# A graph network kernel: a shared degree loop, moved gathers, and reordered steps in two message passes

### What does this kernel compute?

```python
# first network, h = relu(layernorm(x)); every layer:
deg  = segment_sum(concat(w, 2.0 for every node), concat(dst, nodes))
dinv = where(deg > 0, rsqrt(deg), 0)
norm = dinv[src] * w * dinv[dst]
h    = segment_sum(norm[:, None] * (h @ W)[src], dst) + b      # relu between layers
# second network, h = relu(layernorm(x)):
e   = concat([h[src] @ Ws.T, edge_attr @ Ws.T, h[dst] @ Ws.T], axis=1) @ Wa.T
msg = einsum('ei,eio->eo', h[src], W_rel[edge_type]) * e
out = x + segment_sum(msg, dst)
```

### What was edited?

- Relation pass (last pass): in each PE step the order of the three parts is turned round: the matrices of step t-1 are selected first, then the types of step t are turned, then the messages of step t-3 are summed. DVE finishes a pair of blocks from step t-4 in place of t-3.
- Degree loop: the ring of one-hot buffers and of sums grows from 2 to 4. ACT makes the one-hot of every fourth batch, by 12 activations with Abs, one for each slot, and one with Relu over all 1500 columns, after it has emptied the first batch of the same four.
- Setup: ten scalings of the mean and five column masks are folded into the operation behind each of them.
- First layer: PE, ACT and DVE carry the last stages one step earlier, the dense product is ahead of the turn in the step, and the gathers of two of the three edge lists move from its start to the degree loop.
- The pass that ends the first network waits for the 11 gathers of a group in two pieces. The semaphore clears between passes are spread over three engines.

```diff
--- degree loop
-            RING = 2
+            RING = 4
...
+                        for tile, tab in ((lanes_room[0], dst_tab), (lanes_room[1], src_tab)):
+                            pool.indirect_dma_start(
...
-                                     acc[0:BP, b.par, 0:GB * 3 * COLS]).then_inc(s_fin, 1)
+                                     acc[0:BP, b.slot, 0:GB * 3 * COLS]).then_inc(s_fin, 1)
+                            if b.slot == 0:
+                                onehot(b)
+
+                        def onehot(b):
+                            act.copy(own_rows[:, :, :], scal[:, bass.ds((b.n + 3) * GB, GB), DP:DP + G]).then_inc(s_own, 1)
+                            hold(act, s_own, b.round + 1)
+                            for k in range(GB * G):
+                                ins = act.activation(oh[:, RING - 1, k, :], nodes[:, 0:BP], ACT.Abs, scale=-1.0,
+                                                     bias=own_rows[:, k // G, k % G:k % G + 1])
+                            ins.then_inc(s_far, 1)
+                            hold(act, s_far, b.round + 1)
+                            act.activation(oh[:, RING - 1, :, :], oh[:, RING - 1, :, :], ACT.Relu, scale=-1.0,
+                                           bias=ones[:, 0:1]).then_inc(s_hot, 1)
...
                         def onehot(b):
+                            if b.slot == RING - 1:
+                                return
                             if b.from_(RING):
                                 dve.wait_ge(s_mm, b.n - (RING - 1))
...
                         def step(b):
-                            hold(pe, s_oh, b.n + 1)
+                            if b.slot == RING - 1:
+                                hold(pe, s_hot, b.round + 1)
+                            else:
+                                hold(pe, s_oh, b.round * (RING - 1) + (b.slot + 1))
--- setup
-                            c(dve.tensor_scalar(mean[:, :], mean[:, :], 1.0 / C, None, ALU.mult))
-                            dve.tensor_tensor(Y3[:, n, :], X3[:, n, :], spread(mean[:, :], BP, CH * COLS, C),
-                                              ALU.subtract).then_inc(s_cen, 1)
+                            dve.scalar_tensor_tensor(out=Y3[:, n, :], in0=spread(mean[:, :], BP, CH * COLS, C),
+                                                     scalar=-1.0 / C, in1=X3[:, n, :], op0=ALU.mult, op1=ALU.add
+                                                     ).then_inc(s_cen, 1)
...
-                            dve.tensor_scalar(mask[:, j, :, :], dc[:, :, :], float(j), None, ALU.is_equal
-                                              ).then_inc(s_mask, 1)
-                            dve.wait_ge(s_mask, j + 1)
-                            c(dve.tensor_tensor(scal[:, :, WC + j:WC + G * COLS:COLS].rearrange("p b g -> p g b"),
-                                                mask[:, j, :, :], w[:, :, :], ALU.mult))
+                            c(dve.scalar_tensor_tensor(out=scal[:, :, WC + j:WC + G * COLS:COLS].rearrange("p b g -> p g b"),
+                                                       in0=dc[:, :, :], scalar=float(j), in1=w[:, :, :],
+                                                       op0=ALU.is_equal, op1=ALU.mult))
--- between passes
-                        for finished in over:
+                        for finished in over[0::3]:
                             sp.sem_clear(finished)
...
--- first layer
-                        for tile, tab in ((lanes_i[0], dst_tab), (lanes_i[1], src_tab), (lanes_w, w_tab)):
+                        for tile, tab in ((lanes_w, w_tab),):
...
-                            b = t.back(5)
+                            b = t.back(4)
...
-                        run_steps(dve, step, drain=5, head=4 * UNROLL)
+                        run_steps(dve, step, drain=4, head=4 * UNROLL)
...
--- pass that ends the first network
-                        dve.wait_ge(s_g[r.slot], (r.round + 1) * 16 * GT)
-                        for lo, hi in ((0, FIRST_TILES), (FIRST_TILES, GT)):
+                        for piece, (lo, hi) in enumerate(PIECES):
                             n = hi - lo
+                            dve.wait_ge(s_g[r.slot][piece], (r.round + 1) * 16 * n)
...
--- relation pass
-                        b, o = t.back(2), t.back(3)
+                        b, o = t.back(2), t.back(4)
...
                     def step(t):
-                        if t.back(3).has():
-                            sums(t.back(3))
-                        if t.has():
-                            n = tiles_of(t)[2]
...
                         b = t.back(1)
...
                             mm.then_inc(s_w, 1)
+                        if t.has():
+                            n = tiles_of(t)[2]
...
+                        if t.back(3).has():
+                            sums(t.back(3))
```

More of the change, by code:

```diff
@@ L244, in build @@
         TINY = float(np.finfo(np.float32).tiny)
+        src_group = sb("src_of_group_slot", [P, GROUPS, GT], I32)
+        slot_d = sb("dst_of_group_slot", [P, GROUPS, GT])
+        slot_w = sb("weight_of_group_slot", [P, GROUPS, GT])
+        listed = ExitStack()
+        lanes_room = [sb("group_lanes_" + k, [P, ROOM], I32, listed) for k in ("dst", "src")]
+        s_gl = sem("group_lanes_gathered")
         with ExitStack() as both_phases:
@@ L280, in build @@
                 dc = t("dc", [P, G, NB])
-                mask = t("mask", [P, COLS, G, NB], BF16)
                 mean = t("mean", [BP, CH * COLS])
@@ L330, in build @@
                 s_slot = sem("su_slot_values_ready")
-                s_mask = sem("su_column_masks_ready")
                 TAILS = 4 * 2 + 1
@@ L590, in build @@
                 oh = sb("dg_oh", [P, RING, GB * G, BP], BF16, ph)
+                own_rows = sb("dg_rows_of_acts_slots", [P, GB, G], F32, ph)
                 inv = var
@@ L602, in build @@
                 s_oh = sem("dg_onehot_ready")
+                s_own = sem("dg_rows_staged")
+                s_far = sem("dg_distances")
+                s_hot = sem("dg_onehot_by_act")
                 s_mm = sem("dg_blocks_summed")
@@ L642, in _ @@
                         pool.memset(scal[:, :, DI:DI + 2 * COLS], 0.0).then_inc(s_clear, 1)
+                        for tile, tab in ((lanes_room[0], dst_tab), (lanes_room[1], src_tab)):
+                            pool.indirect_dma_start(
+                                out=tile[0:GROUPS, :], out_offset=None, in_=tab.rearrange("(a e) -> a e", a=1),
+                                in_offset=bass.IndirectOffsetOnAxis(ap=begin_i[0:GROUPS, NQ:NQ + 1], axis=1)
+                                ).then_inc(s_gl, 16)
                     @block.sync
@@ L693, in onehot @@
                             dve.tensor_tensor(
-                                oh[:, b.par, :, :], nodes_h[:, :].rearrange("p (a n) -> p a n", a=1)
+                                oh[:, b.slot, :, :], nodes_h[:, :].rearrange("p (a n) -> p a n", a=1)
                                 .broadcast_to([P, GB * G, BP]),
@@ L751, in step @@
                                 for g in range(G):
-                                    mm = pe.matmul(acc[0:BP, b.par, u * 3 * COLS:(u + 1) * 3 * COLS],
-                                                   oh[:, b.par, u * G + g, :],
+                                    mm = pe.matmul(acc[0:BP, b.slot, u * 3 * COLS:(u + 1) * 3 * COLS],
+                                                   oh[:, b.slot, u * G + g, :],
                                                    cut[:, bass.ds(b.n * GB + u, 1), g, :, :]
@@ L909, in _ @@
                     def _(pe):
+                        for finished in over[2::3]:
+                            pe.sem_clear(finished)
                         with pe.If(uncovered(pe, flag)):
@@ L929, in _ @@
                     def _(dve):
+                        for finished in over[1::3]:
+                            dve.sem_clear(finished)
                         with dve.If(uncovered(dve, flag)):
@@ L1120, in first_layer @@
                 s_st = [sem(f"{name}_stored{u}", ph) for u in range(UNROLL)]
-                lanes_room = [sb(name + "_lanes_" + k, [P, ROOM], I32, ph) for k in ("dst", "src")]
                 lanes_i = [tile[0:GROUPS, :] for tile in lanes_room]
@@ L1128, in first_layer @@
                 fit_all = sb(name + "_fit_all", [P, 1], F32, ph)
-                s_gl = sem(name + "_group_lanes_gathered")
                 s_gf = sem(name + "_group_lanes_float", ph)
@@ L1139, in first_layer @@
                 FREE = 2 * P
-                FIT_BLOCK = 12
+                FIT_BLOCK = 13
                 def list_part(k):
@@ L1245, in step @@
                             b = t.back(2)
+                            if b.has():
+                                hold(pe, s_tc, b.n + 1)
+                                if b.from_(1):
+                                    hold(pe, s_act, b.n)
+                                for c in range(COLS):
```

(34 more changed lines are left out.)

3 lines of the change are left out of this document (removed).

### Where does the old version spend its time?

One profiled execution on the slowest core, in us unless ns is written; L12 is line 12 of the kernel. 1 busy time (PEld: TensorE's weight loads), 2 busy tenths in 40 slices (PEclk: granted clock), 3 DMA queues, 4 the chain that ended last, 5 costly groups with the idle time before them and its releaser, 6 DMA issues. The chain is left out here.

```text
span 3273.8 us, 74997 instructions
## 1 busy us (share of the span) xinstructions
PE 2616.6 (80%) x17637; PEld 2409.5 (74%) x17637; DVE 1985.3 (61%) x4543; ACT 1423.2 (43%) x4289; POOL 2222.9 (68%) x2347
## 2 busy tenths in 40 slices
PE   1438888888799999997999999666665558888888
PEld 0438888888699999997999998665555546666666
DVE  8956555555576566654444444455555547777777
ACT  2104444444222222222222222355555538888887
POOL 1017777777577777766777777677777747777775
PEclk9999999999899999998999999755555559999999
DMA  6123333333587777875555555211111111111111
GB/s 110 26 62 79 93 93 89 93 93 93 161 235 220 222 226 224 223 207 144 148 148 151 149 150 145 74 20 19 19 19 19 19 18 17 18 18 17 18 19 17
DMA packets 281699, 320.67 MB, mean 98 GB/s; under 512 B 161994, under 2 KB 184365, under 8 KB 281581
## 3 DMA queue, kind: packets, MB, share of 16 engines
q1 hardware_dynamic: 180951, 191.04, 21.3%
q0 software_dynamic: 75120, 76.93, 12.9%
q10 hardware_dynamic: 25574, 52.09, 4.2%
HBM read 190.71 MB, written 129.92 MB: 98 GB/s over the span
## 5 line engine op out<-in xcount | busy, mean ns | idle before, releaser
L1001 POOL DMA_INDIRECT l_rows<-t,l_idx x960 | 914.0, 952 | 335.1 <-issue 268.2
L1472 DVE TENSOR_SCALAR l_oh<-l_nodes_by_column,l_scalars 127x365 f32<-127x365 f32 (+2 forms) x960 | 506.9, 583 | 546.4 <-PE l_p_sum L1524 539.3
L1524 PE MATMUL l_p_sum<-l_oh,l_rows 128*128 128x219 f32 (+5 forms) x3840 | 683.4, 327 | 46.6 <-DMA l_rows<-t,l_idx 29.4
L1524 PEld LDWEIGHTS l_p_sum<-l_oh,l_rows 128*128 128x128 f32 x3840 | 617.4, 192 | 104.4 <-issue 67.5
L1562 ACT ACTIVATE l_hiddenT<-l_p_sum 128x375 f32<-128x375 f32 (+1 forms) x640 | 241.5, 429 | 806.4 <-PE l_p_sum L1524 796.4
L1001 POOL DMA_INDIRECT l_rows<-y_narrow,l_idx x480 | 457.9, 954 | 146.3 <-issue 131.7
L1885 POOL DMA_INDIRECT rl_rows<-h_and_dot,rl_idx x440 | 415.2, 944 | 161.3 <-issue 110.1
L1754 PE MATMUL l_acc<-l_rowx,l_oh 128*125 128x80 f32 x1520 | 329.5, 417 | 239.8 <-DVE l_rowx L1678 213.3
L1634 POOL DMA_INDIRECT l_rows<-y_narrow,l_idx x440 | 417.2, 948 | 148.5 <-issue 133.8
L1754 PEld LDWEIGHTS l_acc<-l_rowx,l_oh 128*125 128x125 f32 x1520 | 322.2, 331 | 247.0 <-issue 247.0
L1534 PE MATMUL l_p_z<-W,l_hiddenT 128*125 128x128 f32 (+1 forms) x3200 | 393.7, 264 | 0.2
(11 more groups left out here) (225 smaller groups left out, 3701.4 us busy)
## 6 DMA issues: line engine op xcount, KB each, us to landing
l_own<-t SPq DMA_DIRECT2D x320, 280.0 KB
t<-l_post SPq DMA_DIRECT2D x160, 280.0 KB
t<-l_post ACTq DMA_DIRECT2D x160, 280.0 KB
l_rows<-t,l_idx POOLq DMA_INDIRECT x960
l_rows<-y_narrow,l_idx POOLq DMA_INDIRECT x920, 2.3
l_own<-t SPq DMA_DIRECT2D x320, 32.5 KB
rl_rows<-h_and_dot,rl_idx POOLq DMA_INDIRECT x440, 2.3
h_and_dot<-l_h SPq DMA_DIRECT2D x40, 166.0 KB
```

Source lines behind the costliest of these rows:

```text
L1001: pool.indirect_dma_start(out=rows[:, b.slot, g, :], out_offset=None, in_=tab, in_offset=bass.IndirectOffsetOnAxis(ap=idx[:, b.slot, g:g + ...
L1472: ins = dve.tensor_scalar(hot(b.par, g, 0, LIVE), nodes_cp[0:LIVE, :, lo // COLS:hi // COLS], sc[0:LIVE, b.slot, D0 + g:D0 + g + 1], sc[0: ...
L1524: mm = pe.matmul(sum_bank(b.par, k, lo // COLS, hi // COLS), rows[:, b.slot, g, :], hot(b.par, g)[:, first:last, :], start=False, stop=g = ...
```

### What were the times without the change?

| | before |
|---|---|
| median of 3 runs | 3278.55 us (3276.94 to 3280.29) |
| the profiled execution's own time | 3275.6 us |
| its span in the profile | 3273.8 us |
| PE busy | 2616.6 us (80%) |
| DVE busy | 1985.3 us (61%) |
| ACT busy | 1423.2 us (43%) |
| POOL busy | 2222.9 us (68%) |

### What was predicted before the run?

The prediction took POOL to bound both reordered message passes. It summed 18 us (relation pass), 5 (degree loop), 4 (setup) and 6 (first layer's start and drain, clears) to 33 us, giving 3245 us, between 3222 and 3264.

### What happened to the run time?

Run time stayed within half a per cent, down by 0.49%.

| | before | after |
|---|---|---|
| median | 3278.55 us | 3262.32 us (3258.16 to 3265.32, 5 runs) |
| ratio to before | | 0.9951, 95% interval 0.9937 to 0.9966 |
| the profiled execution's own time | 3275.6 us | 3261.46 us |
| its span in the profile | 3273.8 us | 3259.7 us |
| PE, DVE, ACT, POOL busy | 80%, 61%, 43%, 68% | 81%, 61%, 45%, 68% |

The account below looks back on a forecast made before the run.

Parts of the forecast that it names:

- The prediction's reason for the relation pass: Relation pass: with the matrices first, the loop of DVE and PE gets shorter than a step; 18 us counted.
- the forecast range: Whole kernel: a time between 3222 and 3264 us, around the predicted 3245 us.
- the way to the other side: Degree loop costs 20 us, relation pass stays, ACT and PE passing types in one chain: 3288 us; slower given 0.04.
- The bound that it set for this pass: Relation pass: coming down to POOL's pace wins 440 x (1.31 - 1.25) = 27 us at most.
- 7 to 7.7 us for four batches: Degree loop: sharing one-hots with ACT brings four batches from 8.0 us to this, 5 us won.
- the bad case: Degree loop: one-hot on ACT takes 10 us for four batches, emptyings queue, PE stalls, costing 20 us; slower given 0.04.
- 4 us for setup: Setup: DVE loses ten scalings of 0.205 us and five masks of 0.41, with their waits 4 us.
- 6 us for the start and end of the first layer: First layer: two gathers leave its start, its drain is a step shorter, clears are shared; 6 us together.
- The first layer's gathers: First layer: POOL's 319 gathers fill 400 us, so reordered steps of PE, ACT and DVE win almost nothing.

### Why was the prediction wrong?

- **Main cause of the measured gain: a pair of blocks is finished one step later in the relation pass.** That line alone, put into the kernel before, gave 3258.96 us beside 3278.7 us, ratio 0.9937 (0.9922 to 0.9951), 20 us, and the gathers of the pass took 559.1 us where they had taken 575.2 us. The rest of the change without the relation pass won 6 us, and the new order of TensorE's work, which came with the line, cost about 12 us again; that leaves 14 of the measured 16 us. Before, VectorE's messages of a group's first step, TensorE's sums and matrices behind them, the messages of the third step and again TensorE made a loop of 14.08 us a group, and both of VectorE's steps in that loop carried the finishing of a pair, 3.11 us each in place of 2.97. The later finish moves it into the other two steps, and a group takes 13.82 us, 0.26 x 40 = 10 us over the pass's 40 groups.
- **A second part of that gain goes with TensorE's clock.** In the kernel before, eight of the 39 measured group times of the pass were about 1.6 us longer, and seven of them began with a fall of the granted clock; in one it was 0.50 for 3.4 us behind a wait of 1.33 us, and ten matmuls took 2.59 us in place of 1.59. With the later finish the wait is 1.20 us and three groups of 15.4 to 15.6 us are left. Over the nine kernels of this study the falls during the pass's gathers rise with the longest wait that TensorE repeats there: none at 0.95 and 1.03 us, 3 and 4 at 1.20 and 1.24, 8 and 10 at 1.33 and 1.37, 45 at 1.57 us. That the shorter wait is the reason is still argued and not shown, as no kernel changed the wait alone, and the same wait of 1.33 us passed without a fall one group later. The Trainium skill, "TensorE: Matmul & The Clock Gate", section "Part 1: The HAM clock gate", says that the gate knows only two states, half and full rate; by that rule a fall halves the rate, and the traces agree: their records of the granted clock hold 0.50 and 1.00 and nothing between.
- **The prediction's reason for the relation pass failed.** It rightly put GpSimd's waits there on VectorE's messages and TensorE's sums ahead of the matrices, and said that having the matrices ahead of the sums would win 18 us. The order alone made the kernel 4% slower, 3416.28 us, because VectorE then waited 3.0 us for the sums of each pair; a group grew from 14.08 to 17.1 us. Beside the later finish the order still costs: both together gave 0.9982 (0.9971 to 0.9992) where the finish alone gave 0.9937, and the whole change without the order gave 0.9915 (0.9898 to 0.9931) where it gives 0.9951 (0.9937 to 0.9966) with it. The prediction did not look at the later finish at all. That the time still fell into the forecast range is luck: a line without a term in the sum won what the order lost. What it named as the way to the other side, a chain in which ScalarE and TensorE pass the types to and fro, is what the order brought: 3.51 us a step of three tiles, 13.96 us a group. The profiled executions show 2 to 8 us of this cost in the pass; the times say 12 to 15 us. Part of the difference lies in the choice of the profiled executions: those of the two kernels with the later finish and the former order were the slowest of their runs, 3264.97 and 3260.89 us for medians of 3258.96 and 3256.29. Where the rest lies stays open.
- **The bound that it set for this pass held.** It said that GpSimd's pace allows 27 us at most (440 x 0.06 is 26.4). GpSimd's longer gaps, less the 0.30 us that stand between any two gathers, add up to 27.4 us before, 13.3 us in the kernel after, and 12.1 us in that kernel without the new order.
- **The degree loop was mis-sized, in sign too.** Forecast: 7 to 7.7 us for four batches in place of 8.0, 5 us won. Measured: 10.35 us for four batches in place of 8.3, and the stretch grew from 119.0 to 122.3 us; with the loop put back it took 119.1 us. The one-hot of ScalarE cost what was estimated: twelve activations in 3.59 us and 1.55 us for the Relu. The missing terms were TensorE's. First, the sum counted two of its four batches, as if it had room for the others, but it was nearly full. The timeline of the kernel before shows it start a batch every 1.9 to 2.4 us:

```profile
120.98 1.73 PE L752 MATMUL dg_acc<-dg_cut,dg_oh 128*125 x12 [0.17 <-issue]
...
123.06 1.69 PE L752 MATMUL dg_acc<-dg_cut,dg_oh 128*125 x12 [0.36 <-DVE dg_oh L693]
...
124.96 1.72 PE L752 MATMUL dg_acc<-dg_cut,dg_oh 128*125 x12 [0.21 <-issue]
...
127.33 1.77 PE L752 MATMUL dg_acc<-dg_cut,dg_oh 128*125 x12 [0.65 <-ACT dg_parts L667]
...
129.27 1.69 PE L752 MATMUL dg_acc<-dg_cut,dg_oh 128*125 x12 [0.17 <-issue]
```

  A batch takes 1.7 to 1.8 us and 0.65 us more stand ahead of every fourth, so TensorE itself needs about 8 us for four, and relieving VectorE could win almost nothing. Second, in the kernel after two of TensorE's batches come strictly behind ScalarE's one-hot, and ScalarE starts the next one only behind the second of them:

```profile
118.88 0.20 ACT L684 COPY dg_rows_of_acts_slots<-scal 128x12 f32 x1
119.17 3.59 ACT L687 ACTIVATE dg_oh<-nodes,dg_rows_of_acts_slots 128x125 bf16<-128x125 f32 x12
...
120.88 1.71 PE L781 MATMUL dg_acc<-dg_cut,dg_oh 128*125 x12 [0.32 <-issue]
...
122.85 1.55 ACT L691 ACTIVATE dg_oh<-dg_oh,ones 128x1500 bf16<-128x1500 bf16 x1
124.30 0.30 ACT L678 COPY dg_parts<-dg_acc 125x60 f32 x2
...
124.78 1.72 PE L781 MATMUL dg_acc<-dg_cut,dg_oh 128*125 x12 [2.19 <-ACT dg_parts L678]
...
127.14 1.77 PE L781 MATMUL dg_acc<-dg_cut,dg_oh 128*125 x12 [0.65 <-ACT dg_parts L678]
...
129.22 0.20 ACT L684 COPY dg_rows_of_acts_slots<-scal 128x12 f32 x1
```

  From 118.88 to 124.40 us ScalarE makes its one-hot; TensorE waits 2.19 us for it (the row names the emptyings, which ended just behind it), needs until about 129 us for two batches with the 0.65 us between them, and at 129.22 us ScalarE begins again. The forecast of 7 to 7.7 us left 1.4 to 2.1 us for these two batches and the emptyings (less 12 x 0.32, 1.58 for the Relu and 0.2 for a copy); they take 4.7 us. What it named as the bad case, 10 us for four batches, is what happened, but it cost 3.3 us and not 20, largely because TensorE, with the larger ring, stood still for less time while VectorE worked on a finished section: the gap in its batches behind the first section was 14.5 us before and 7.4 us after, behind the second 8.9 and 4.4 us. No table load was added by the Abs and Relu of the loop: two loads in the whole kernel before, two after. The Trainium skill, "ScalarE: Activation LUTs", section "Table sets: the hidden batching unit", says that cheap functions such as abs and relu lie in every set, and the trace agrees.
- **Setup was sized well, and the stretches between passes nearly.** Forecast: 4 us for setup and 6 us for the start and end of the first layer with the shared clears. From the second of the ten centrings to the first one-hot of the degree loop it took 70.9 us in each of the four kernels with the former setup and 67.4 us in each of the five with the new one, 3.5 us less: 1.4 us up to the last centring, from the scalings, and 2.1 us behind it, from the five comparisons. In the two profiled executions the degree loop began only 2.3 us earlier, because the second centring began at 26.8 us in place of 25.6 us; with the former setup it began anywhere between 25.6 and 27.0 us, so that is spread. The stretches ahead of and behind the first layer's gathers were 2.6 and 2.2 us shorter, 4.8 us in place of 6. With the relation pass put back, all the rest of the change together won 6 us (ratio 0.9983, 0.9974 to 0.9991), after the loss in the degree loop.
- **The first layer's gathers were forecast to keep their time, and took 4.6 us longer.** Their pace did not change; three of them at the start came 4.4 us late in all, while TensorE's matmuls ran at half their later speed. In all nine kernels of this study the record of TensorE's granted clock has its first entry, 1.00, at the moment when the matmuls get faster, and none before. Where that moment lay between 256.2 and 263.3 us there were no gaps (five kernels, one of them with the new steps); where it lay between 266.2 and 285.3 us the gaps came to 4.1 to 12.3 us (four kernels, one of them with the former steps). So the lost time goes with a late rise of TensorE's speed. Why the rise comes when it does was not found, and the change is not shown to be its cause.

### What carries over to other kernels?

When an engine's waits alternate with another's, look for the loop that spans several steps, and see which pieces of side work lie inside it: moving 0.95 us of side work into the steps outside made the loop 0.26 us a group shorter and won 20 us in all, while reordering the work that the loop waits for lost. An engine's idle time in a row, put down to another engine, does not say that it has room; read the start-to-start time of its batches in the timeline before taking load from the engine beside it. When work is handed to an engine that also empties results in order, count the steps that must follow it before it can begin again.

### What did the runs show of the hardware?

- TensorE's granted clock fell to its lower level, 0.50, for 3.4 us inside a stretch in which it was busy for 70 of 80 us, behind a wait of no more than 1.33 us. Before, there were eight such falls in the 40 groups of the relation pass, and where a fall began a group the group took about 1.6 us longer. Over nine kernels the falls rose from none at a longest repeated wait of 0.95 us to 45 at 1.57 us.
- At the start of the first layer ten matmuls took 2.42 us and a little later 1.32 us. The record of the granted clock begins, with 1.00, at the moment of the change, which lay between 256 and 285 us in the nine kernels. Ahead of it TensorE was busy in all of the 21 us from 245 to 266 us in the kernel after and still had the slower speed. That this is the lower level fits the times; the record has no entry that shows it.
- A gather of 128 rows mostly cost GpSimd 0.945 us and 0.30 us until the next in every pass; twelve activations of 125 columns that write bf16 took 0.30 us each one behind the other, although each is recorded with 386 ns.
